# Slot update: gate visits merged, bias matmuls with 128 rows, two steps moved by one gate group

### What does this kernel compute?

```python
xn = layernorm(x)
w, k, u = xn @ Wp[:, :1024] + .., xn @ Wp[:, 1024:2048] + .., xn @ Wu + bu
s = sigmoid(w) * (s * tanh(k) + u) + (1 - sigmoid(w)) * s      # scan over t; y = all s
out1 = y @ Wo + bo
h = gelu([xn, slot_mean] @ w1 + b1);  logits = (h @ w2 + b2) / (|tau| + 0.1)
alpha = softmax over the top 8 of the 64 logits
si = (alpha.T @ xn) / (alpha.sum(t) + 1e-8)
gi, gh = si @ Wih.T + bih, S @ Whh.T + bhh                     # three gates of 1024 each
r, z = sigmoid(i_r + h_r), sigmoid(i_z + h_z);  n = tanh(i_n + r * h_n)
S_new = (1 - z) * n + z * S
q, k, v = S_new @ wq + bq, S_new @ wk + bk, S_new @ wv + bv
y = S_new + softmax(q @ k.T / 16) @ v
sv = (layernorm(y) * ln_g + ln_b) @ wvp + bvp
out = x + out1 + alpha @ sv @ wo + bo_ffn
```

### What does the change do?

The three gates' matmuls (`st_gi`) run behind one gate group, 12, instead of behind 11, 12 and 13. The scores move from group 2 to group 3, where the values are. The transpose of the new state moves from group 21 to 22, the statistics of y from 14 to 15. The selector and the bias tile get 128 rows; the selector's new rows are zeros, read from memory with the rest, and the bias tile is set to zero by GpSimd before its rows are loaded.

```diff
-BIAS_ROWS = 18
...
+    gp.memset(t.bias_t, 0.0).then_inc(sem["gp_zero"], 1)
     gp.wait_ge(sem["ld_x0"], 16)
...
+    gp.wait_ge(sem["gp_zero"], 1)
     gp.dma_start(out=t.bias_t[0:6, :], in_=t.i_bih.rearrange("(a b) -> a b", a=6)).then_inc(
...
                     elif g == 8:
                         st_si_T()
-                    elif g == 11:
+                    elif g == 12:
                         st_gi(0)
-                    elif g == 12:
                         st_gi(1)
-                    elif g == 13:
                         st_gi(2)
-                    elif g == 21:
+                    elif g == 22:
                         st_snew_T()
                     elif g == 23:
                         st_qk()
                 if ph == NPH - 1:
-                    if g == 2:
+                    if g == 3:
                         st_scores()
-                    elif g == 3:
                         st_v()
...
-                    elif g == 14:
+                    elif g == 15:
                         st_y_stats()
...
-    t.i_sel = din("bias_sel", [BIAS_ROWS, BIAS_OFF[-1]], BF16)
+    t.i_sel = din("bias_sel", [128, BIAS_OFF[-1]], BF16)
...
-    t.bias_s = new("bias_s", [BIAS_ROWS, BIAS_OFF[-1]], BF16)[:]
-    t.bias_t = new("bias_t", [BIAS_ROWS, 512], BF16)[:]
+    t.bias_s = new("bias_s", [128, BIAS_OFF[-1]], BF16)[:]
+    t.bias_t = new("bias_t", [128, 512], BF16)[:]
...
-    sel = np.zeros((BIAS_ROWS, BIAS_OFF[-1]), dtype=ml_dtypes.bfloat16)
+    sel = np.zeros((128, BIAS_OFF[-1]), dtype=ml_dtypes.bfloat16)
```

More of the change, by code:

```diff
@@ L66 @@
 SEMS = (
-    ["ld_const", "ld_rows", "ld_w1t", "ld_w1s", "ld_w2", "ld_s0", "ld_bias"]
+    ["ld_const", "ld_rows", "ld_w1t", "ld_w1s", "ld_w2", "ld_s0", "gp_zero", "ld_bias"]
     + [f"ld_wp{j}" for j in range(ND)]
```

### What does the profiler show before the change?

The page is one execution under the profiler, slowest core; times in us unless marked ns, Lnnn a source line. Parts: engine busy times, 40 slices in busy tenths (PEclk is TensorE's granted clock), DMA queues, the critical chain, the costliest instruction groups (busy, mean ns, idle before and its releaser), DMA issues.

```text
span 1096.3 us, 15600 instructions; the slowest of 8 cores (1093.7 to 1096.3 us)
## 1 busy us (share of the span) xinstructions
PE 1065.2 (97%) x5401; PEld 484.9 (44%) x5509; DVE 641.8 (59%) x1123; ACT 458.4 (42%) x693; POOL 21.3 (2%) x41
## 2 busy tenths in 40 slices
PE   3999999999999999999999999999999999999998
PEld 1444444444444444444444444444444444444443
DVE  3676756767666766765757676647567333333323
ACT  4256474674684584555475563634244000000000
POOL 0010000000000000000000000010000000000000
PEclk9999999999999999999999999999999999999999
DMA  8992318413528437528050508186794899999998
GB/s 164 200 220 57 115 38 193 117 58 96 155 39 192 116 77 155 154 35 197 1 126 28 154 1 192 25 147 109 117 171 127 286 336 326 316 335 324 326 326 301
DMA packets 98567, 176.79 MB, mean 161 GB/s; under 512 B 62359, under 2 KB 66875, under 8 KB 92731
## 3 DMA queue, kind: packets, MB, share of 16 engines
q1 hardware_dynamic: 80907, 111.61, 36.2%
q0 software_dynamic: 8224, 30.63, 17.8%
q10 hardware_dynamic: 9360, 33.56, 7.5%
HBM read 143.49 MB, written 48.23 MB: 175 GB/s over the span
## 4 chain that ended last, share of the span: by engine, by line
PE 82%; SPq 7%; DMA 6%; DVE 1%; issue 1%; DVEq 1%; ACT 1%; ACTq 0%
PE ps L352 58%; PE ps L329 10%; PE ps L577 9%; DMA sb_ys<-ys_out 4%; SPq L140 4%; SPq L146 3%; PE ps L290 1%; DMA out<-sb_xo 1%; PE ps L339 1%; DMA sb_x_sl<-x 1%; DVEq L643 1%; PE ps L595 1%; PE ps L371 1%; PE ps L405 1%; DVE sb_cols L642 0%
## 5 line engine op out<-in xcount | busy, mean ns | idle before, releaser
L352 PE MATMUL ps<-sb_xn_f,sb_wp 128*128 128x512 bf16 x2995 | 675.8, 380 | 6.0 <-DVE sb_xn_f L657 0.9
L352 PEld LDWEIGHTS ps<-sb_xn_f,sb_wp 128*128 128x128 bf16 x3072 | 298.4, 98 | 359.5 <-issue 8.6
L716 DVE SCALAR_TENSOR_TENSOR sb_a_sb<-sb_g_sb,sb_s_sb 128x512 f32<-128x512 f32 x128 | 88.6, 693 | 177.9 <-ACT sb_s_sb L985 172.5
L912 DVE TENSOR_TENSOR sb_xo<-ps,sb_xo 128x1024 f32<-128x1024 f32 x63 | 75.3, 1222 | 161.9 <-PE ps L595 94.7
L982 ACT ACTIVATE sb_g_sb<-ps,sb_cols 128x512 f32<-128x512 f32 x128 | 87.6, 685 | 188.0 <-PE ps L352 184.4
L726 DVE TENSOR_TENSOR_SCAN sb_ys<-sb_a_sb,sb_ys,sb_b_sb 128x512 bf16<-128x512 f32 x120 | 154.1, 1284 | 9.0
L985 ACT ACTIVATE sb_s_sb<-ps,sb_cols 128x512 f32<-128x512 f32 x128 | 87.5, 683 | 106.4 <-PE ps L352 103.6
L577 PE MATMUL ps<-sb_Wo,sb_yo 128*128 128x512 bf16 x564 | 125.1, 379 | 0.7 <-issue 0.2
L19 ACT ACT_TABLE_LOAD x95 | 121.9, 1283 | 2.7 <-PEq L1105 1.1
L329 PE MATMUL ps<-sb_xn_f,sb_w1t 128*128 128x512 bf16 x505 | 120.1, 379 | 0.4
L642 DVE BATCH_NORM_STATS2 sb_cols<-sb_x_sl 128x6 f32<-128x512 f32 x128 | 81.1, 675 | 49.8 <-DMA sb_x_sl<-x 49.8
(11 more groups left out here) (151 smaller groups left out, 285.5 us busy)
## 6 DMA issues: line engine op xcount, KB each, us to landing
sb_x_sl<-x SPq DMA_DIRECT2D x32, 1024.0 KB, 9.5
sb_xo<-x SPq DMA_DIRECT2D x32, 1024.0 KB, 36.9
out<-sb_xo ACTq DMA_DIRECT2D x63, 512.0 KB, 12.6
ys_out<-sb_ys SPq DMA_DIRECT2D x14, 1024.0 KB, 11.9
sb_yo<-ys_out SPq DMA_DIRECT2D x9, 1024.0 KB, 41.0
sb_wp<-wp_pk POOLq DMA_DIRECT2D x8, 768.0 KB, 11.6
sb_cw<-Whh_pk POOLq DMA_DIRECT2D x6, 1024.0 KB, 17.1
sb_ys<-ys_out SPq DMA_DIRECT2D x5, 1024.0 KB, 42.7
```

The lines of the kernel that those rows point to most:

```text
L352: mm = pe.matmul(W[w_bank(g)], t.wp[:, j].rearrange("p (c k m) -> p c k m", c=3, k=ND)[:, c, k], t.xn_f[:, ph % 3, k, :], start=(k == 0), ...
L716: ve.scalar_tensor_tensor(t.a_sb, t.g_sb[:, j % 2, :], -2.0, t.s2_sb[:, j % 2, :], ALU.mult, ALU.mult)
L912: ve.tensor_add(t.xo[n % NXB][:, i, :], t.pair[i], t.xo[n % NXB][:, i, :]).then_inc(sem["ve_add"], 1)
```

### How fast was the old version?

| | |
|---|---|
| time, median of 3 runs | 1098.89 us (1098.66 to 1099.58) |
| profiled execution: its time, its span | 1097.89 us, 1096.3 us |
| TensorE matmul busy | 1065.2 us, 97% of the span |
| VectorE, ScalarE busy | 59%, 42% |
| granted TensorE clock of each core | 1.0 |
| first of 40 slices: DMA busy, rate | 8 tenths, 164 GB/s |
| TensorE's waits in all for: the first normalized tiles, weights `wp` | 17.2 us, 0.9 us (2 times) |
| matmuls of the three gates (L405), all | 774.3 to 783.2 us |
| bias matmuls (L358) | 12, in six pairs, 321.0 to 860.2 us |

### What happened to the run time?

The edit hardly moved the run time (-0.19%).

The change takes 1096.57 us (median of 19 runs) against 1098.77 us before (19 runs): ratio 0.9981, 95% interval 0.9974 to 0.9987, so by the ratio 2.1 us less (1.4 to 2.9); the medians differ by 2.2. Two runs of each kernel took 4% or more longer, at a lower granted clock on some cores, and the ratio leaves them out. The profiled execution's span went from 1096.3 to 1094.0 us, with the granted clock at 1.0 on core 0, the core shown.

A forecast was written before the change was run, and what follows sets the result against it. TensorE, busy 97% of the span in the gate stage, was taken as the bound, so savings move the end almost one for one: 0.4 + 0.2 + 0.6 + 0.1 + 0.6 = 1.9 us, giving 1097.0 us, range 1095.7 to 1098.6.

The forecast's parts named there:

- Merged visits: Gate stage: one visit for three gates drops four tile-width changes, 0.4 us; scores with values drop one visit, 0.2 us.
- Bias with 128 rows: Six bias pairs: with 128 rows each should follow at the 0.217 us pitch instead of 0.31 us, saving 0.6 us.
- State transpose: Transpose one group later: its 0.96 us wait moves to the query and key matmuls; about 0.1 us is kept.
- Statistics: Statistics matmul of y: its 0.61 us wait is won in full, its VectorE reader being behind a scan anyway; 0.6 us.
- The start: Load at the start: 110 extra selector rows, 169 KB, may take back about 1 us if weights wait for all.
- slow case: Whole kernel: a full microsecond lost at the start and waits behind longer visits eating the rest give 1099.5 us.

### Why was the prediction right?

The kernel got 2.1 us faster (1.4 to 2.9), from 1098.77 to 1096.57 us; 1097.0 us was forecast, 1.9 us less. The cause is that TensorE, which runs the gate stage without a pause, lost three kinds of small gaps, and they add up: putting each part of the change back alone showed 0.84 us for the statistics, 0.73 for the merged visits, about 0.7 for the bias rows and 0.0 for the state transpose, 2.3 us together. The traces of before and after show the same 2.3 us, on every core, from the first step the change touches to the output stage. The forecast's mechanism, that each saving on a saturated TensorE moves the end one for one, held.

- **Merged visits: 0.4 + 0.2 us forecast, 0.73 measured.** The step of about 0.1 us between full-width and half-width matmuls was read from the starts of neighbours (1.84 us for eight matmuls that take 1.74 at the pitch). With the visits taken apart again the same starts were 1.83 to 1.85 us apart, where the merged ones are 1.73; two visits less were worth 0.45 us, the scores' 0.28. The scores brought more than two borders, since their two small matmuls now start beside the value matmuls instead of standing alone for 0.15 us. The page "TensorEngine Tiling" of the Trainium skill (section "Key Properties") says that a change of tiling mode drains TensorE. The trace agrees as far as it can show it: each border between 128x128 and 128x64 matmuls starts 0.10 to 0.12 us late.
- **Bias with 128 rows: 0.6 us forecast, 0.7 measured.** The forecast took the late start of the 18-row pair (0.31 instead of 0.217 us), six times. With 18 rows put back a gate-hidden visit (half-width matmuls and a bias pair) took 2.18 us against 2.06; the extra 0.02 us lies behind the pair. The change adds 110 rows of zeros to multiply and is still faster: with the same number of rows as its neighbours the matmul follows at the pitch. Why 18 rows start late no run shows.
- **State transpose: 0.1 us forecast, 0.0 measured.** It used to wait 0.96 us for VectorE, and the forecast said that this wait would only move to the query and key matmuls, whose input VectorE copies behind its scan. It did: 1.04 us there in the change, and with the transpose put back at its old place TensorE reaches the query matmuls after the same 317.66 us, counted from a bias pair far ahead of both. The forecast's own working, 802.31 - 801.61 = 0.7 us of new wait, would have left 0.26 us, not 0.1: it let TensorE start the moment the copy ends, but it starts 0.25 us after that in either order, which is why nothing is left. The wait's length in the list told nothing of what removing it was worth; the time at which VectorE ends the copy did, and that is set by 6.38 us of VectorE's own work, the same in both orders.
- **Statistics: 0.6 us forecast, 0.84 measured with them put back alone; this term was mis-sized.** The step that failed was to take the idle time shown, 0.61 us, as the price of the wait. Idle time begins at the modelled end of the last matmul (0.38 us after its start), but without the wait the next matmul would have started 0.217 us after it. So 0.16 us of the gap hides inside the matmul's own bar, and another 0.07 us came from the matmul behind, which starts 0.21 us after the statistics instead of 0.14 (0.25 in the kernel before; why it differs is open). The page "Perfetto Trace Analysis" of the Trainium skill (section "Tensor Engine Instruction (MATMUL, LD_WEIGHTS)") states that TensorE's end times in a profile are computed, not observed. The trace agrees, since ends overlap the next starts by 0.16 us all through the gate stage.
- **The start: up to 1 us feared, none of it found.** The larger selector (169 KB more) was priced as if the weights would wait for it. Its transfer is issued at 66.2 us, and TensorE's last wait for weights ended at 62.10, so it can't lie on that path. The waits for weights on the core shown did grow, from 0.9 to 1.9 us, but they are over before the transfer is issued, and five of the eight cores of the change list none; at 71 us TensorE was 0.11 us ahead of the kernel before. That the forecast kept it out of the sum was right, but reading where the transfer is issued would have settled it. Its slow case, 1099.5 us, does not follow from its terms either: 1 us lost and every saving eaten makes 1099.9. Nor did the longer visit make a wait: behind the merged gates the next gate group starts 0.31 us after the bias (781.42 to 781.73 in the run with the statistics put back), as behind the gate-hidden ones.
- **The end: nothing was forecast to be lost, and nothing was on seven of eight cores.** On them no wait for spilled results is listed, and from the second of the output stage's slot parts to the last TensorE takes 216.44 us before and after. On core 0, which was the slowest in both profiled executions, that wait went from 0.6 to 0.8 us; with the visits apart it stood on core 7 instead, with 1.0 us. It comes and goes between cores, like the next one.
- **Not explained by the change:** 0.11 us of core 0's lead arises at the start, and 0.17 us at a gate group behind the logits, where the two traces differ by a wait that comes and goes between cores.

The overshoot of the statistics, 0.24 us, and the small ones of visits and rows, less the 0.1 us that the transpose did not bring, make the 0.4 us between 1.9 forecast and 2.3 in the traces. The measured times, with 1.4 to 2.9 us, can't tell these two apart.

### What carries over to other kernels?

On a saturated TensorE, price gaps from start to start against the pitch, not by the idle time listed: 0.61 us of idle cost 0.84. Half-width matmuls between full ones cost about 0.1 us at each border here, and a pair with 18 rows among matmuls with 128 another 0.12, so group them, and pad rows with zeros if that lets a matmul join its neighbours. Before moving a step off a wait, look at when its reader's other input, or the copy in between, is ready: if another engine's program order fixes that time, the wait only changes its name.

### What was not expected of the hardware?

A bias matmul of 18 rows delayed its start by 0.09 us and its successor by 0.02 us against one of 128 rows on the same columns, though both stream 512 columns. A wait on TensorE also costs beyond the wait: the matmul behind the two small statistics matmuls started 0.21 us after them when they had waited (0.25 in the kernel before) and 0.14 us when they had not. And the idle time that a profile lists need not be the price of a wait: 0.61 us listed was worth 0.84.
